# Weighted sums of the last three key blocks for two heads at once, outputs scaled by ScalarE and added by GpSimd, in an attention layer between two feed-forward halves

## The chip, the cores and the metric

The kernel runs on all 8 cores of one Trainium2 chip. Each core computes a quarter of the queries of one of the two batch entries. The cores don't talk to each other. The time is that of the slowest core, in device microseconds (us); the time before is the median of three runs.

A core has five engines, each of which works through its own list of instructions in order and waits on semaphores that others raise: TensorE (PE in the profile; its weight loads are PEld), VectorE (DVE), ScalarE (ACT), GpSimd (POOL) and SyncE (SP), which here only issues transfers.

## What is computed

A block of three parts on x of 2 x 1024 x 128, f32: half a feed-forward step, attention, and half a feed-forward step again.

```python
x = x + 0.5 * ffn(layernorm(x), W_r, W_k, W_v, mu_r, mu_k)
x = x + attn(layernorm(x), wq, bq, wk, bk, wv, bv, wo, bo)
x = x + 0.5 * ffn(layernorm(x), W_r, W_k, W_v, mu_r, mu_k)

# attn: 16 heads of 64, rotary positions on q and k, causal
scores = jnp.einsum('bhqd,bhkd->bhqk', q, k)
scores = jnp.where(causal[None, None], -jnp.inf, scores)
attn = jax.nn.softmax(scores / math.sqrt(DK), axis=-1)
out = jnp.einsum('bhqk,bhkd->bhqd', attn, v)
return out.transpose(0, 2, 1, 3).reshape(Bx, Sx, H * DV) @ wo.T + bo

# ffn: x_prev is x one token earlier
r = jax.nn.sigmoid(xr @ W_r.T)
k_act = jnp.square(jax.nn.relu(xk @ W_k.T))
out = r * (k_act @ W_v.T)
```

## The kernel before, in words

**Tiling.** A core has 1024 keys in 8 blocks of 128 and 264 queries (8 pieces of 33; one of a piece is a halo for the feed-forward step). Since attention is causal, key block b meets only the last 264 - 33b queries. The eight block results of a head lie in three score banks of PSUM ("parts"): blocks 0 and 1, blocks 2, 4 and 3, blocks 5, 7 and 6. The queries also come as three tiles of 88.

**A head.** `first_scores(h, part)` (line 905) multiplies keys KS and queries QS and adds the causal mask by matmuls with an identity. `begin_max` (ScalarE) and `maximum` (VectorE) take the column-wise maximum over the blocks; `transpose_max` (TensorE), `reduce_max` (VectorE), `max_rows` (TensorE) and `shift_rows` (VectorE) turn it into a row of shifts in QB. `second_scores(h)` (line 930) adds the low parts of the product and that shift. `exponentials(h)` (ScalarE) writes three parts to PT. `weigh_tokens(h, parts)` (line 965) multiplies them with the normalized tokens XN, so the weighted sums of tokens stand in one bank (Y_BANK); `copy_weighted` (ScalarE) copies them to Y; `project_out(h)` (line 983) multiplies them with the head's product of value and output weights, three tiles of 88x130, into PROJ_BANK; the 129th column is the softmax denominator. `add_output(h)` (VectorE, line 731) takes its reciprocal and adds the scaled tiles to XQ, one instruction a tile.

**Keys and queries** of four heads are made in three units (Q, K, K): `project` (TensorE, two halves), `products` (VectorE), `rotate` (GpSimd: two sums, then two remainders), `round_unit` (ScalarE, between the sums and the remainders). The first six units are made ahead of the heads; units of groups 2 and 3 are made at h = 1, 2, 3 and 5, 6, 7 (`UNIT_AT`). GpSimd and ScalarE work on the unit of step h - 1 in their iteration h.

**What sets the order.** Each engine's program is written out by hand as one loop over h. TensorE runs `second_scores(h)`, the weighing of head h - 1, `first_scores` of heads h + 1 and h + 2, and `project_out(h - 2)`. An instruction that waits holds up everything behind it on its engine. The arrays are kept in rings: two slots for PT and Y, five for keys, eight for queries, five score banks.

## Time and profile before

| | |
|---|---|
| time, median of 3 runs | 181.19 us (180.35 to 181.95) |
| the profiled execution, its own time | 182.71 us |
| its span on the slowest core (core 2) | 180.8 us; the other cores 173.5 to 176.5 |
| TensorE busy | 152.9 us (85%), 992 matmul instructions |
| weight loads | 132.4 us (73%) |
| VectorE busy | 117.1 us (65%), 344 |
| ScalarE busy | 61.9 us (34%), 139 |
| GpSimd busy | 66.5 us (37%), 82 |

The span has three stretches. Up to about 80 us the first feed-forward half, the projections of eight heads and the loading of keys run, with gaps on each engine. From there to about 160 us stands the loop over heads, in which TensorE is busy in nine tenths or more of every slice at full granted clock. The end is the last outputs and the second feed-forward half. In the rows a time is counted from the start of the span; a group of instructions on one line is merged into one row with its count. The ends of matmuls are modelled and overlap, so the time from the start of one group to the start of the next says how long a group holds TensorE.

### The profile page before, as it was taken

The numbers are of one execution on the slowest core, as the hardware profiler recorded it, in microseconds if no ns is written. First come the engines' busy times: TensorE is split into PE (matmuls) and PEld (weight loads), VectorE is DVE, ScalarE is ACT, GpSimd is POOL, SyncE is SP. The second block draws the span as 40 slices with busy tenths as digits, with TensorE's granted clock in tenths as the row PEclk, the third lists the DMA queues.
The fourth block names the chain that finished last, engine by engine and source line by source line (L and its number), as shares of the span: only waits on it lengthen the run. The fifth ranks groups of instructions, "written<-read, shape, count | busy, mean of one in ns | idle before, by whom it ended". The sixth has DMA issues, their size and how long they took to land.

```text
span 180.8 us, 3016 instructions; the slowest of 8 cores (173.5 to 180.8 us)
## 1 busy us (share of the span) xinstructions
PE 152.9 (85%) x992; PEld 132.4 (73%) x992; DVE 117.1 (65%) x344; ACT 61.9 (34%) x139; POOL 66.5 (37%) x82
## 2 busy tenths in 40 slices
PE   0079946988875578999999999999999999999891
PEld 0063735977532466998999999999999999998561
DVE  1661595818967387457897889896777666744432
ACT  3046120250341345413434613535444233334011
POOL 5330575261958526430559630828500000000100
PEclk9999996555999555569999999999999999999999
DMA  3999940000259997559988699975696920000001
GB/s 82 196 234 187 399 144 5 0 0 0 68 125 229 228 223 153 153 129 234 226 195 220 134 231 221 224 189 141 144 202 148 207 44 4 0 0 4 0 0 30
DMA packets 12852, 24.21 MB, mean 134 GB/s; under 512 B 2731, under 2 KB 8982, under 8 KB 12453
## 3 DMA queue, kind: packets, MB, share of 16 engines
q1 hardware_dynamic: 12837, 24.02, 57.6%
q8 instruction: 8, 0.13, 0.3%
q14 instruction: 7, 0.06, 0.1%
HBM read 8.93 MB, written 2.43 MB: 63 GB/s over the span
## 4 chain that ended last, share of the span: by engine, by line
PE 69%; DVE 13%; DMA 7%; SPq 3%; issue 3%; POOL 3%; ACT 1%; DVEq 0%
PE PS L978 22%; PE PS L940 8%; PE PS L916 7%; PE PS L995 6%; PE PS L902 5%; PE PS L872 4%; PE PS L956 3%; DVE X L650 3%; DMA X<-in_x 3%; DMA KS<-parts_k 3%; DVE early L712 2%; DVE rt L688 2%; PE PS L822 2%; PE PS L816 2%; PE PS L962 2%
## 5 line engine op out<-in xcount | busy, mean ns | idle before, releaser
L978 PE MATMUL PS<-early,XN 128*128 128x264 f32 (+7 forms) x256 | 47.1, 320 | 0.0
L712 DVE TENSOR_TENSOR early<-PS,early 128x231 f32<-128x231 f32 (+6 forms) x112 | 32.8, 293 | 13.0 <-PE PS L927 5.8
L978 PEld LDWEIGHTS PS<-early,XN 128*128 128x128 f32 x256 | 38.7, 196 | 2.0
L916 PE MATMUL PS<-QS,KS 128*128 128x264 f32 (+7 forms) x128 | 28.7, 330 | 3.1 <-DMA KS<-parts_k 3.1
L451 POOL TENSOR_TENSOR rt<-rt 128x512 f32<-128x512 f32 (+1 forms) x22 | 23.3, 1082 | 19.4 <-DVE rt L688 19.4
L562 ACT ACTIVATE early<-PS 128x496 f32<-128x496 f32 (+1 forms) x48 | 21.0, 502 | 15.2 <-PE PS L940 15.2
L916 PEld LDWEIGHTS PS<-QS,KS 128*128 128x128 f32 x128 | 22.3, 216 | 3.7 <-issue 3.5
L688 DVE SCALAR_TENSOR_TENSOR rt<-PS,b_all,rope_k 128x512 f32<-128x512 f32 x32 | 22.2, 743 | 1.9 <-PE PS L902 1.6
L455 POOL TENSOR_TENSOR parts_k<-rt,parts_k 128x512 f32<-128x512 f32 x14 | 17.5, 1273 | 8.8 <-ACT parts_k L545 8.8
L553 ACT ACTIVATE early<-PS 128x264 f32<-128x264 f32 x16 | 6.3, 391 | 41.1 <-PE PS L927 41.1
L940 PE MATMUL PS<-QB,KB 67*128 67x264 f32 (+7 forms) x128 | 18.8, 292 | 0.4 <-DVE QB L727 0.4
L940 PEld LDWEIGHTS PS<-QB,KB 67*128 67x128 f32 x128 | 17.3, 208 | 0.6 <-issue 0.6
L902 PE MATMUL PS<-xs,ws 128*128 128x512 f32 x48 | 15.3, 444 | 1.5 <-DVE rt L688 1.5
L995 PE MATMUL PS<-VO,Y 128*88 128x130 f32 x96 | 15.4, 284 | 0.8 <-ACT Y L569 0.5
L470 POOL TENSOR_TENSOR var_eps<-mv,eps 88x3 f32<-88x3 f32 x1 | 0.2, 190 | 42.0 <-DVE mv L788 42.0
L717 DVE TENSOR_REDUCE neg_max<-PS 88x3 f32<-88x384 f32 x16 | 8.8, 552 | 8.8 <-PE PS L956 8.8
L742 DVE SCALAR_TENSOR_TENSOR XQ<-PS,recip,XQ 88x128 f32<-88x128 f32 x48 | 13.8, 341 | 1.0 <-POOL XQ L466 0.5
L816 PE MATMUL PS<-ident,XN 128*128 128x128 f32 (+2 forms) x18 | 4.7, 414 | 9.8 <-DVE XN L611 9.6
L902 PEld LDWEIGHTS PS<-xs,ws 128*128 128x128 f32 x48 | 9.1, 211 | 3.9 <-DVE rt L688 2.6
L995 PEld LDWEIGHTS PS<-VO,Y 128*88 128x88 f32 x96 | 11.0, 158 | 1.2 <-issue 0.6
L927 PE MATMUL PS<-mask_bf,ident_bf 128*128 128x66 bf16 (+3 forms) x80 | 11.2, 208 | 0.0
L816 PEld LDWEIGHTS PS<-ident,XN 128*128 128x128 f32 (+2 forms) x18 | 3.4, 215 | 10.5 <-issue 7.9
(104 smaller groups left out, 208.0 us busy)
## 6 DMA issues: line engine op xcount, KB each, us to landing
KS<-parts_k SPq DMA_DIRECT2D x64, 128.0 KB, 3.9
KB<-parts_k SPq DMA_DIRECT2D x32, 128.0 KB, 3.7
q_scratch<-parts_q SPq DMA_DIRECT2D x16, 132.0 KB, 2.5
QS<-q_scratch SPq DMA_DIRECT2D x8, 264.0 KB, 4.0
rope_k<-in_rope_k SPq DMA_DIRECT2D x1, 2048.0 KB, 18.7
QB<-q_scratch SPq DMA_DIRECT2D x4, 264.0 KB, 4.9
rt<-in_w SPq DMA_DIRECT2D x1, 1024.0 KB, 7.8
rope_q<-in_rope_q SPq DMA_DIRECT2D x1, 528.0 KB, 13.0
```

The source lines that it names most:

```text
L451: pool.tensor_tensor(place[:, 2 * half, :], place[:, 2 * half, :], place[:, 3 - 2 * half, :], ALU.add).then_inc(sums_ready, 1)
L455: pool.tensor_tensor(unit_parts(g, u, 2 + half), place[:, 2 * half, :], unit_parts(g, u, half), ALU.subtract).then_inc(part_rests_ready, 1)
L562: act.activation(PT[:, h % 2, PART_START[part]:PART_START[part] + n], PS[:, bank_of(h, part), 0:n], ACT.Exp).then_inc(exps_ready, 1)
L688: dve.scalar_tensor_tensor(out=rt[:, n % 2, 2 * half + k, cols], in0=PS[:, fill_bank(fill), cols], scalar=b_all[:, g, what:what + 1], in1= ...
L712: dve.tensor_tensor(place, PS[:, bank_of(h, part), start:start + cols_of(b)], place, ALU.max).then_inc(max_steps, 1)
L742: dve.scalar_tensor_tensor(out=XQ[:, t, :], in0=bank[:, t, 0:E], scalar=recip[:, h % 2, t:t + 1], in1=XQ[:, t, :], op0=ALU.mult, op1=ALU.a ...
L816: done = pe.transpose(PS[:, g, k * P:k * P + width], XN[rows, t, :], ident[rows, 0:width])
L902: done = pe.matmul(place, weights[:, a, :], tokens[:, b, :], start=(n == 0), stop=(n == 2))
L916: pe.matmul(bank[:, start:start + cols_of(b) + extra(b)], KS[:, slot, b * P:(b + 1) * P], QS[:, h % Q_RING, b * PITCH - extra(b):], start= ...
L940: done = pe.matmul(bank[:, start:start + cols_of(b) + extra(b)], KB[:, slot, b * P:(b + 1) * P], QB[:, h % Q_RING, b * PITCH - extra(b):], ...
L978: done = pe.matmul(PS[:, Y_BANK, b * PITCH:NQ], XN[:, b, :], PT[:, h % 2, col:col + cols_of(b)], start=(b == 0), stop=(b == PARTS[2][-1][0]))
L995: done = pe.matmul(PS[0:QT, out_bank(h), t * OUT_PITCH:(t + 1) * OUT_PITCH], Y[:, h % 2, t * QT:(t + 1) * QT], VO[:, h, :], start=True, st ...
```

## The change

It touches six places of the loop over heads.

- **Two heads at once.** Blocks 5 to 7 get a layout of their own (236 columns, in the order 5, 6, 7) in a ring PT_small of four slots. `weigh_tokens` weighs blocks 0 to 4 of a head; `weigh_pair(h)`, at the end of even steps, weighs blocks 5 to 7 of heads h - 1 and h in one matmul a block (and pass) into free columns of Y_BANK. `add_pair` (VectorE) adds these sums to the columns of both heads in Y, which gets four slots. Heads 14 and 15 are weighed one by one.
- **Scaling and adding.** VectorE still takes the reciprocal; `scale_output(h)` (ScalarE, three ACTIVATEs with a scale per partition) reads the output bank and writes to `scaled`, and `add_output(h)` on GpSimd adds it to XQ in one instruction. Only head 15 keeps the old way.
- **One head later.** `project_out(h - 3)` stands in step h, and waits for the scaling of head h - 4 instead of VectorE's additions.
- **TensorE's order** in a step is written anew, once for steps with a unit and once for steps without one.
- **ScalarE's order.** `exponentials`, `scale_output(h - 4)`, `round_unit`, `copy_weighted`, and `begin_max` last. Before it stood second.
- **Masks.** Strips of equal distance go in one matmul: four mask matmuls a head instead of five.

```diff
-PARTS = [[(0, 0), (1, 264)], [(2, 0), (4, 198), (3, 330)], [(5, 0), (7, 100), (6, 134)]]
+PARTS = [[(0, 0), (1, 264)], [(2, 0), (4, 198), (3, 330)], [(5, 0), (6, 102), (7, 202)]]
...
+SMALL_START = PITCH * PARTS[2][0][0]
+SMALL_COLS = NQ - SMALL_START
+SMALL_RING = 4
+PAIRED_HEADS = H - 2
+Y_RING = 4
...
         def out_bank(h):
-            return PROJ_BANK if h < H - 1 else MAX_BANK
+            return {H - 1: MAX_BANK, H - 3: 3}.get(h, PROJ_BANK)
...
+            def add_output(h):
+
+                pool.wait_ge(outputs_scaled, h + 1)
...
+                pool.tensor_tensor(XQ[:, :, :], XQ[:, :, :], scaled[:, h % 2, :, :],
+                                   ALU.add).then_inc(outputs_added, QTILES)
+
             for h in range(H):
+                if h >= 4:
+                    add_output(h - 4)
                 if h - 1 in UNIT_AT:
                     rotate(*UNIT_AT[h - 1])
...
+            def scale_output(h):
+
+                act.wait_ge(recips_ready, h + 1)
...
+                for t in range(QTILES):
+                    done = act.activation(scaled[:, h % 2, t, :], PS[0:QT, out_bank(h), t * OUT_PITCH:t * OUT_PITCH + E],
+                                          ACT.Copy, scale=recip[:, h % 2, t:t + 1])
+                done.then_inc(outputs_scaled, 1)
...
             for h in range(H):
                 exponentials(h)
+                if h >= 4:
+                    scale_output(h - 4)
+                if h - 1 in UNIT_AT:
+                    round_unit(*UNIT_AT[h - 1])
+                if h:
+                    copy_weighted(h - 1)
                 if h + 2 < H:
                     begin_max(h + 2)
...
-                if h - 1 in UNIT_AT:
-                    round_unit(*UNIT_AT[h - 1])
-                if h:
-                    copy_weighted(h - 1)
                 if h == H - 1:
 
                     act.activation(warm[:, :], eps[0:1, 0:1], ACT.Sigmoid)
+            for h in range(H - 4, H - 1):
+                scale_output(h)
             copy_weighted(H - 1)
...
+            def add_pair(h):
+
+                dve.wait_ge(pair_ready, h // 2 + 1)
+                dve.wait_ge(weighted_copied, h + 1)
+                place = Y[:, (h - 1) % Y_RING:(h - 1) % Y_RING + 2, SMALL_START:NQ]
+                dve.tensor_tensor(place, pair_sums(), place, ALU.add).then_inc(pair_added, 1)
...
-                if h + 2 < H:
+                if h + 2 < H and h in UNIT_AT:
                     maximum(h + 2, 0)
                 if h + 1 < H:
                     shift_rows(h + 1)
+                if h + 2 < H and h not in UNIT_AT:
+                    maximum(h + 2, 0)
+                if h and h % 2 == 0:
+                    add_pair(h - 1)
...
+            def weigh_pair(h):
+
+                pe.wait_ge(exps_ready, score_no(h, 2) + 1)
                 pe.wait_ge(weighted_copied, h + 1)
...
+                    done = pe.matmul(pair_sums()[:, :, b * PITCH - SMALL_START:], XN[:, b, :],
+                                     PT_small[:, slot:slot + 2, col:col + cols_of(b)],
+                                     start=False, stop=(b == PARTS[2][-1][0]), skip_group_check=True)
...
+            def project_out(h):
+                if h < PAIRED_HEADS:
+                    pe.wait_ge(pair_added, h // 2 + 1)
...
+                elif out_bank(h) == PROJ_BANK and h:
+                    pe.wait_ge(outputs_scaled, h if h < PAIRED_HEADS else PAIRED_HEADS - 1)
...
+            for h in range(H - 1):
                 second_scores(h)
                 if h in UNIT_AT:
                     project(*UNIT_AT[h], 0, h)
+                    weigh_tokens(h - 1, 0)
+                    first_scores(h + 1, 2)
+                    project(*UNIT_AT[h], 1, h)
+                    weigh_tokens(h - 1, 1)
+                    first_scores(h + 2, 0)
+                    transpose_max(h + 1)
+                    max_rows(h + 1)
+                    first_scores(h + 2, 1)
+                    if h % 2 == 0:
+                        weigh_pair(h - 1)
+                    if h >= 3:
+                        project_out(h - 3)
+                    continue
...
+            second_scores(H - 1)
+            weigh_tokens(H - 2, 0)
+            project_out(H - 4)
+            weigh_tokens(H - 2, 1)
+            weigh_tokens(H - 2, 2)
+            project_out(H - 3)
+            weigh_tokens(H - 1, 0)
+            project_out(H - 2)
+            weigh_tokens(H - 1, 1)
+            weigh_tokens(H - 1, 2)
+            project_out(H - 1)
```

**TensorE, the middle of a step without a unit.** Before (L956 transposes, L978 weighing, L995 outputs, L962 `max_rows`, L916 `first_scores`, L927 masks), from the transposes on:

```order
L956 MATMUL PS<-ident,early 88x128 [waits products_ready,aux_ready,max_steps]
L956 MATMUL PS<-ident,early 88x128 x2
L978 MATMUL PS<-early,XN 128x99 [waits exps_ready]
L978 MATMUL PS<-early,XN 128x33
L978 MATMUL PS<-early,XN 128x66
L995 MATMUL PS<-VO,Y 88x130 [waits outputs_added,products_ready,weighted_copied]
L962 MATMUL PS<-ident,neg_max 3x88 [waits max_reduced]
```

In the changed program (L1075 outputs, L1016 transposes, L1043 weighing, L1022 `max_rows`), from the outputs on:

```order
L1043 MATMUL PS<-early,XN 128x231 [waits exps_ready]
L1075 MATMUL PS<-VO,Y 88x130 [waits outputs_scaled,products_ready,pair_added]
L1075 MATMUL PS<-VO,Y 88x130 x2
L1016 MATMUL PS<-ident,early 88x128 [waits products_ready,aux_ready,max_steps]
L1016 MATMUL PS<-ident,early 88x128 x2
L1043 MATMUL PS<-early,XN 128x198 [waits exps_ready]
L1043 MATMUL PS<-early,XN 128x132
L1043 MATMUL PS<-early,XN 128x165
L1022 MATMUL PS<-ident,neg_max 3x88 [waits max_reduced]
```

All three output tiles moved ahead of the transposes, with a wait for ScalarE's scaling, and blocks 2 to 4 stand where blocks 5 to 7 stood.

**ScalarE in step 4** (a unit of step 3 is rounded here). Before (L562 exponentials, L553 `begin_max`, L545 rounding, L569 copy of the weighted sums):

```order
L562 ACTIVATE early<-PS 128x496 [waits weighted_ready,shifted] x2
L562 ACTIVATE early<-PS 128x200 [waits weighted_ready,shifted]
L553 ACTIVATE early<-PS 128x264 [waits max_transposed,scores_ready]
L545 ACTIVATE parts_k<-rt 128x512 [waits sums_ready] x2
L569 ACTIVATE Y<-PS 128x264 [waits outputs_ready,weighted_ready]
```

In the changed program (L597 exponentials, L608 scaling, L574 rounding, L616 copy, L582 `begin_max`):

```order
L597 ACTIVATE early<-PS 128x496 [waits weighted_ready,shifted] x2
L597 ACTIVATE PT_small<-PS 128x236 [waits pair_ready,weighted_ready,shifted]
L608 ACTIVATE X<-PS,recip 88x128 [waits x1_stored,recips_ready]
L608 ACTIVATE X<-PS,recip 88x128 x2
L574 ACTIVATE parts_k<-rt 128x512 [waits sums_ready] x2
L616 ACTIVATE Y<-PS 128x264 [waits weighted_ready]
L582 ACTIVATE early<-PS 128x264 [waits max_transposed,scores_ready]
```

The scaling of head 0 stands between the exponentials and the rounding, and `begin_max` has moved from ahead of the rounding to the end.

**GpSimd in the same place.** In the changed program, from the rotation of the unit of step 2 to that of step 3 (L466 sums, L470 remainders, L483 the addition of an output; before, the rows L451 and L455 of the two units follow each other with nothing between):

```order
L466 TENSOR_TENSOR rt<-rt 128x512 [waits products_ready] x2
L470 TENSOR_TENSOR parts_k<-rt,parts_k 128x512 [waits part_heads_ready] x2
L483 TENSOR_TENSOR XQ<-XQ,X 88x384 [waits xq_ready,outputs_scaled]
L466 TENSOR_TENSOR rt<-rt 128x512 [waits products_ready] x2
L470 TENSOR_TENSOR parts_k<-rt,parts_k 128x512 [waits part_heads_ready] x2
```

An addition that waits for ScalarE's scaling now stands ahead of the sums that ScalarE's rounding waits for.

## Rows read from the trace of the kernel before

**Rows 1.** Timeline, step 10 on TensorE, ScalarE's exponentials: start us, us, engine, line
```profile
132.91 1.07 PE L940 MATMUL PS<-QB,KB 67*128 67x264 f32 x8
133.42 1.29 ACT L562 ACTIVATE early<-PS 128x496 f32<-128x496 f32 x3 [1.06 <-PE PS L940]
133.81 1.08 PE L978 MATMUL PS<-early,XN 128*128 128x264 f32 x4
134.56 0.58 PE L916 MATMUL PS<-QS,KS 128*128 128x100 f32 x3
...
135.06 1.09 PE L978 MATMUL PS<-early,XN 128*128 128x198 f32 x6
135.87 0.51 PE L916 MATMUL PS<-QS,KS 128*128 128x264 f32 x2
...
136.26 0.51 PE L956 MATMUL PS<-ident,early 128*88 128x128 f32 x3
136.60 0.78 PE L978 MATMUL PS<-early,XN 128*128 128x99 f32 x6
137.22 0.41 PE L995 MATMUL PS<-VO,Y 128*88 128x130 f32 x2
...
137.49 0.55 PE L916 MATMUL PS<-QS,KS 128*128 128x198 f32 x3
...
137.95 0.66 PE L995 MATMUL PS<-VO,Y 128*88 128x130 f32 x4
138.36 0.47 PE L940 MATMUL PS<-QB,KB 67*128 67x264 f32 x2
```

**Rows 2.** Groups by shape: busy us, mean ns of one, idle time before
```profile
L742 DVE SCALAR_TENSOR_TENSOR XQ<-PS,recip,XQ 88x128 f32<-88x128 f32 x48 | 13.8, 341 | 1.0 <-POOL XQ L466 0.5
...
L545 ACT ACTIVATE parts_k<-rt 128x512 fp32r<-128x512 f32 x14 | 8.2, 624 | 3.8 <-POOL rt L451 3.8
...
L466 POOL TENSOR_TENSOR XQ<-XQ,bo 88x384 f32<-88x384 f32 x1 | 1.0, 1001 | 0.0
...
L526 ACT ACTIVATE xq<-PS 128x128 fp32r<-128x128 f32 x2 | 0.6, 278 | 0.6 <-PE PS L816 0.5
```

**Rows 3.** Timeline, step 4: GpSimd's sums, ScalarE's rounding and copy
```profile
97.57 2.49 POOL L451 TENSOR_TENSOR rt<-rt 128x512 f32<-128x512 f32 x2
...
99.99 1.14 ACT L545 ACTIVATE parts_k<-rt 128x512 fp32r<-128x512 f32 x2
...
101.03 0.38 ACT L569 ACTIVATE Y<-PS 128x264 f32<-128x264 f32 x1
```

**Rows 4.** Timeline, step 6 (with a K unit), from its start to the next step
```profile
107.96 1.07 PE L940 MATMUL PS<-QB,KB 67*128 67x264 f32 x8
...
112.69 0.51 PE L956 MATMUL PS<-ident,early 128*88 128x128 f32 x3
...
113.71 0.38 DVE L712 TENSOR_TENSOR early<-PS,early 128x231 f32<-128x231 f32 x1
...
113.85 0.24 PE L962 MATMUL PS<-ident,neg_max 88*3 88x88 f32 x1
...
114.13 0.42 DVE L727 TENSOR_TENSOR QB<-PS,tile_of 3x264 fp32r<-3x264 f32 x1
...
114.97 0.57 PE L940 MATMUL PS<-QB,KB 67*128 67x264 f32 x3
```

**Rows 5.** Timeline, the end: last `second_scores`, Sigmoid table, last copy, last outputs
```profile
159.95 1.06 PE L940 MATMUL PS<-QB,KB 67*128 67x264 f32 x8 [0.15 <-DVE QB L727]
...
163.84 1.28 ACT L588 ACT_TABLE_LOAD   x1
...
167.70 0.39 ACT L569 ACTIVATE Y<-PS 128x264 f32<-128x264 f32 x1 [2.37 <-PE PS L978]
...
168.15 0.90 PE L995 MATMUL PS<-VO,Y 128*88 128x130 f32 x6 [0.48 <-ACT Y L569]
```

**Rows 6.** Stretches: length, busy PE, PEld, DVE, ACT, POOL, clock, DMA share, GB/s
```profile
58.00:60.00 2.00, 0.00 (x0) 0.00 (x0) 0.00 (x0) 0.00 (x0) 2.00 (x2) 0.81 1.09 246
```

More of the change, by code:

```diff
@@ L761, in _ @@
             for h in range(H):
[L762 to L763 removed]
+                if h >= 4:
+                    add_output(h - 4)
                 if h in UNIT_AT:
@@ L775, in _ @@
                     shift_rows(h + 1)
+                if h + 2 < H and h not in UNIT_AT:
+                    maximum(h + 2, 0)
+                if h and h % 2 == 0:
+                    add_pair(h - 1)
                 if h + 2 < H:
                     maximum(h + 2, 1)
-            for h in range(H - 3, H):
+            for h in range(H - 4, H):
                 add_output(h)
@@ L918, in first_scores @@
                               skip_group_check=True)
[L919 to L927 removed]
+                for count, start, distance in STRIPS[part]:
+                    begin = bank_of(h, part) * CHUNK + start
+                    strips = banks[:, begin:begin + count * distance].rearrange("p (c n) -> p c n", c=count)
+                    done = pe.matmul(strips[:, :, 0:PITCH], ident_bf[:, :],
+                                     mask_bf[:, 1:1 + PITCH].unsqueeze(1).to_broadcast([P, count, PITCH]),
+                                     start=False, stop=False, skip_group_check=True)
                 done.then_inc(scores_ready, 1)
@@ L1024, in _ @@
             first_scores(1, 1)
-            for h in range(H):
+            for h in range(H - 1):
                 second_scores(h)
@@ L1037, in _ @@
+                if h >= 3:
+                    project_out(h - 3)
+                transpose_max(h + 1)
+                if h:
+                    weigh_tokens(h - 1, 1)
+                max_rows(h + 1)
                 if h + 2 < H:
                     first_scores(h + 2, 0)
-                if h + 1 < H:
-                    transpose_max(h + 1)
-                if h:
-                    weigh_tokens(h - 1, (2,))
-                begun = h >= 2 and h not in UNIT_AT
-                if begun:
-                    project_out(h - 2, range(1))
@@ L1046, in _ @@
-                if h + 1 < H:
-                    max_rows(h + 1)
-                if h + 2 < H:
-                    first_scores(h + 2, 1)
-                if h >= 2:
-                    project_out(h - 2, range(begun, QTILES))
-            weigh_tokens(H - 1, (0,))
+                    first_scores(h + 2, 1)
+                if h and h % 2 == 0:
+                    weigh_pair(h - 1)
+            second_scores(H - 1)
+            weigh_tokens(H - 2, 0)
+            project_out(H - 4)
+            weigh_tokens(H - 2, 1)
```

130 lines of the change are left out of this document (72 added, 58 removed).

## The prediction

> **What bounds the kernel now.** I read the spans by core first, then the busy slices, then the timeline of the slowest core step by step. "Step h" is one pass of TensorE's loop over heads. A step is short (h = 0, 4, 8 to 14) or long (h = 1, 2, 3, 5, 6, 7, with a projection unit in it). Times with a plus are counted from the first `second_scores` matmul of the step.
>
> In a short step TensorE runs its groups one behind the other with no idle time noted, and the step is their sum: 132.91 to 138.36, 5.45 us [rows 1]. It reads as `second_scores` 0.90, blocks 0 and 1 0.75, `first_scores` part 2 with its mask strips 0.50, blocks 2 to 4 0.81, `first_scores` part 0 0.39, transposes 0.34, blocks 5 to 7 0.62, outputs and `max_rows` 0.27, `first_scores` part 1 0.46, the rest of the outputs 0.41 [rows 1]. A long step takes 107.96 to 114.97, 7.01 us, and VectorE is nearly as late as TensorE in it: `max_rows` at +5.89 follows 1.16 after the transposes began, and 0.96 of that used to be filled by the transposes and blocks 5 to 7 [rows 1, 4]. ScalarE and GpSimd have slack. So removing TensorE work pays in full in short steps, unless TensorE then waits for another engine.
>
> **What is taken away.** Blocks 5 to 7 are six passes per head (the f32 matmul runs in two), 0.62 us, 0.103 each although they are 99, 66 and 33 columns wide. Blocks 2 to 4 (495 columns) take 0.81, that is 1.64 ns a column [rows 1]. For two heads at once the widths are 198, 132 and 66: 330 columns at 1.64 ns are 0.54, and two narrow passes at 0.103 are 0.21, together **0.75** instead of 1.24. Bounds: all columns at 1.64 ns, 0.65; no gain at all, 1.24. Seven pairs save 3.4 us. One mask matmul a head goes too, a few hundredths, which I leave out. VectorE loses 45 scaled additions (341 ns each, [rows 2]) and gets seven additions of 198 columns, at most 0.38 each (231 columns, [rows 4]); such an addition lies beside the 0.90 of `second_scores`, and if it had no cover it would cost its 0.38 in seven steps. DMA issues are the same.
>
> **What is added on the path.** Head h-4 is scaled by ScalarE in step h, behind the exponentials of step h, and TensorE's `project_out(h-3)`, which writes the same bank, waits for it. The exponentials run from +0.51 to +1.80 [rows 1]; 36 more columns make it +1.83. The trace has no ScalarE read of 128 columns with a per-partition scale. Bounds for one: the plain copy of 128 columns, 278 ns [rows 2], and the copy of 264 columns, 0.38 [rows 3]. I take the 341 ns of VectorE's scaled read of the same 88x128 operand, nearest in shape and operands [rows 2]. Two ScalarE operations in a row overlap by 0.11 (2 x 0.624 against 1.14, [rows 2, 3]), so three take 0.81 (0.62 to 0.92). They end at +2.64, and 0.06 later TensorE goes on (167.70 + 0.39 against 168.15, [rows 5]): +2.70.
>
> The Trainium skill, page "ScalarE: Activation LUTs", section "What ACT_TABLE_LOAD costs", has each pointer operand add about 93 ns to an ACTIVATE, by which I estimate 0.39 for one and 0.97 for three, and a total of 13.6 us in place of the 11.8 below; no run here shows it yet.
>
> *Short steps 9 to 14.* TensorE reaches `project_out` at 0.90 + 0.75 + 0.50 = +2.15 and waits 0.55. The rest follows without a gap: outputs 0.68 to +3.38, `max_rows` 1.16 after the transposes began at +4.54, where TensorE arrives at +4.53, and the shifted rows at +4.54 + 0.28 + 0.42 + 0.15 = +5.39 [rows 4, 5] where TensorE needs them at 5.45 - 0.62 + 0.55 = 5.38. So an odd step takes 5.38 (-0.07), and an even one, with the pair, 6.13 (+0.68). Three of each: **+1.8**.
>
> *Steps 4 and 8.* GpSimd has the addition of head h-4 ahead of the unit's rotation. It starts at +2.70, takes 1.00 (same shape, [rows 2]), and the two rotary sums take 2.49 [rows 3], to +6.19. ScalarE rounds the second half at +6.25, is free 0.52 later [rows 3], and only then copies the weighted sums, which stood behind the rounding in the program before too, but then the sums began in time: +6.77 to +7.15. The pair on TensorE waits for that copy (same PSUM bank), from +5.38 to +7.21, and takes 0.75: 7.96 against 5.45, twice: **+5.0**.
>
> *Step 7.* The same delay, but what waits is `begin_max`, now behind the copy: +7.04 to +7.43. VectorE's next maximum follows it and in a long step stands ahead of `shift_rows`: 0.06 + 0.42 + 0.42 + 0.15 more [rows 4, 5], 8.48 against 7.01: **+1.5**.
>
> *Other long steps.* TensorE now has nothing between the transposes and `max_rows`, so the 0.62 saved becomes waiting for VectorE. Odd ones stay as they are. Step 6 gets the pair: 5.89 + 0.03 + 0.46 + 0.75 + 0.68 = 7.81, **+0.8**; step 2 has lost an output, **+0.1**. Step 0 loses `first_scores` as cover for its maximum, an estimate of **+0.4** [rows 1].
>
> *End.* From the last `second_scores` to the last `project_out` it is 8.20 now [rows 5]. After: 0.90 + 0.75, wait to +2.70, `project_out(12)` 0.68, blocks 2 to 7 1.43 to +4.81, `project_out(13)` 0.68, blocks 0 and 1 0.75 to +6.24. ScalarE copies at +5.0 to +5.4, then has the Sigmoid table load of 1.28 [rows 5], to +6.7, and scales head 12 only behind it, to +7.5; TensorE goes on at +7.57: 0.68, 1.43, 0.2 and 0.45 to the last output, 10.33: **+2.1**.
>
> Sum: 1.8 + 5.0 + 1.5 + 0.8 + 0.1 + 0.4 + 2.1 = **11.7**, rounded terms; 11.8 unrounded. The profiled execution stood at 182.71, 1.5 above the median of the runs, since one core was late in the first 60 us; the steps have the same length on the other cores. So I add to the median: 181.2 + 11.8 = **193.0 us** (194.5 for the profiled one).
>
> Own bounds: the scaling counts eleven times on the path (steps 4, 7 to 14, twice in the end), -0.19 to +0.12 each; the pair seven times, -0.10 to +0.49 each. That is 190.2 to 197.7.
>
> **Rivals.** *Faster:* ScalarE and GpSimd keep up and only the 3.4 us remain: 177.8. It decides only where three scalings end by +2.09, in 0.26 us together, less than one plain copy of 128 columns, and where the addition on GpSimd does not start behind them. Against it speaks each row above.
>
> *Slower, but mildly:* the addition and rotary sums start earlier than I read, or the copy in steps 4 and 8 and `begin_max` in step 7 come ahead of the rounding. Then the 6.5 us of these three steps shrink to the 0.55 and the pairs of the other short steps, 2 x 0.68: 187.9. The instruction order speaks against it: both engines work strictly down their rows.
>
> *TensorE's clock falls:* between 58 and 60 us TensorE stood still for the whole stretch and the granted clock went from full to half in it (0.81 on average, [rows 6]); in steps 4 and 8 it would stand still for 1.8 us. One short step at half clock costs its 4.8 us of matmuls again: 198 or more.
> The Trainium skill, page "TensorE: Matmul & The Clock Gate", Part 1, says that the throttled clock is the default and activity releases it; the row agrees, with 2.00 us idle, and 1.8 is near it.
>
> **How the numbers follow.** Forecast 0.64, mild 0.14, clock 0.14, faster 0.04, about the same (several terms small at once) 0.04. The range 187 to 199 takes in the forecast with its bounds, most of the mild case and the cheaper half of the clock's. About 1% is what a measurement of this kernel can tell from no change. Faster by more 0.04, within 0.04, slower by more 0.92.
>
> **What would show it.** In the profile after: TensorE idle 0.5 to 0.6 ahead of `project_out` in each of steps 9 to 14, released by ScalarE's scaling; 1.8 ahead of the pair in steps 4 and 8, released by the copy to Y; 1.4 ahead of `second_scores(8)`, released by VectorE; 0.8 ahead of `max_rows` in long steps; 1.3 ahead of `project_out(14)`. Pairs of 0.75, short steps of 5.4 and 6.1. It would be wrong if TensorE shows no idle time at `project_out`, if GpSimd's sums of steps 4, 7 and 8 begin before +3, or if the granted clock leaves full speed after 85 us.

## The result, and the profile after

The changed kernel takes **197.21 us** (median of 4 runs, 196.97 to 198.25) beside 181.49 for the kernel before (4 runs, 180.35 to 181.95): ratio 1.090, 95% interval 1.083 to 1.097. It is 15.7 us slower; the forecast was 11.8 slower, 193.0 us, with a range of 187 to 199. In some executions of any of these kernels the cores of one die show a lower granted clock than the others and run longer; the ratios, and the times in the table of experiments, leave these out.

The page of the profile after (span; busy us, share and instructions of each engine; granted clock of TensorE in 40 slices; then groups with busy us, mean ns of one, and idle time before them with its releaser):

```profile
span 195.2 us, 2953 instructions; the slowest of 8 cores (191.4 to 195.2 us)
...
PE 154.4 (79%) x934; PEld 129.8 (66%) x934; DVE 107.4 (55%) x306; ACT 74.3 (38%) x184; POOL 81.1 (42%) x97
...
PEclk9999985558995555899999999958999999999999
...
L483 POOL TENSOR_TENSOR XQ<-XQ,X 88x384 f32<-88x384 f32 x15 | 14.9, 996 | 56.2 <-ACT X L608 39.5
...
L1075 PE MATMUL PS<-VO,Y 128*88 128x130 f32 x96 | 14.6, 290 | 5.7 <-ACT X L608 5.2
...
L608 ACT ACTIVATE X<-PS,recip 88x128 f32<-88x128 f32 x45 | 12.9, 362 | 0.8 <-DVE recip L795 0.5
```

TensorE has no less busy time than before, although it issues 58 matmuls fewer; it waits 5.2 us for ScalarE's scaling ahead of `project_out` (L1075), and its clock, which before stood at full speed from 80 us to the end of the loop, shows a dip there now (the 5 and 8 in slices 27 and 28). VectorE was relieved (117.1 to 107.4 us); what that relief bought is tried below.

Step 10 of the timeline after, which answers to [rows 1] (start us, us, engine, line, operation; in brackets the idle time before it and its releaser):

```profile
141.35 1.06 PE L1000 MATMUL PS<-QB,KB 67*128 67x264 f32 x8
...
142.80 0.38 ACT L597 ACTIVATE PT_small<-PS 128x236 f32<-128x236 f32 x1
...
143.06 0.17 DVE L795 RECIPROCAL recip<-PS 88x3 f32<-88x3 f32 x1
143.26 0.87 ACT L608 ACTIVATE X<-PS,recip 88x128 f32<-88x128 f32 x3
...
144.28 0.87 PE L1075 MATMUL PS<-VO,Y 128*88 128x130 f32 x6 [0.57 <-ACT X L608]
144.98 0.49 PE L1016 MATMUL PS<-ident,early 128*88 128x128 f32 x3
...
146.16 0.24 PE L1022 MATMUL PS<-ident,neg_max 88*3 88x88 f32 x1
...
147.03 0.98 PE L1055 MATMUL PS<-PT_small,XN 128*128 128x198 f32 x6
...
147.82 1.05 PE L1000 MATMUL PS<-QB,KB 67*128 67x264 f32 x8
```

The three scalings take 0.87, TensorE goes on 0.15 behind them, at +2.93, and the pair holds it for 0.79 (147.03 to 147.82). The step takes 6.47.

Step 4, which answers to [rows 3]:

```profile
96.22 1.05 PE L1000 MATMUL PS<-QB,KB 67*128 67x264 f32 x8
...
98.93 0.99 POOL L483 TENSOR_TENSOR XQ<-XQ,X 88x384 f32<-88x384 f32 x1 [4.74 <-issue]
...
99.88 2.49 POOL L466 TENSOR_TENSOR rt<-rt 128x512 f32<-128x512 f32 x2
...
102.41 0.63 ACT L574 ACTIVATE parts_k<-rt 128x512 fp32r<-128x512 f32 x1 [0.60 <-POOL rt L466]
102.94 0.37 ACT L616 ACTIVATE Y<-PS 128x264 f32<-128x264 f32 x1
...
103.46 0.97 PE L1055 MATMUL PS<-PT_small,XN 128*128 128x198 f32 x6 [1.61 <-ACT Y L616]
...
104.24 0.96 PE L1000 MATMUL PS<-QB,KB 67*128 67x264 f32 x7
```

It is the forecast queue, row by row: the addition at +2.71, the sums at +3.66, the second rounding at +6.19, the copy at +6.72, the pair at +7.24, the next step at +8.02. In step 7 `begin_max` stands at the same place of the queue, and VectorE's maximum waits 1.69 for it ahead of `shift_rows`:

```profile
124.86 0.88 PE L1075 MATMUL PS<-VO,Y 128*88 128x130 f32 x6
...
126.01 0.40 DVE L763 TENSOR_TENSOR early<-PS,early 128x231 f32<-128x231 f32 x1 [1.69 <-ACT early L582]
126.44 0.42 DVE L778 TENSOR_TENSOR QB<-PS,tile_of 3x264 fp32r<-3x264 f32 x1
...
127.01 1.86 PE L1000 MATMUL PS<-QB,KB 67*128 67x264 f32 x8 [1.26 <-DVE QB L778]
```

There `second_scores(8)` takes 1.86 in place of 1.05. The stretches around it (length, busy us of PE, PEld, DVE, ACT, POOL, granted clock, DMA share, GB/s), as in [rows 6]:

```profile
124.00:126.00 2.00, 1.37 (x12) 1.14 (x12) 0.32 (x1) 1.39 (x4) 2.00 (x3) 1.00 0.55 143
126.00:128.00 2.00, 0.99 (x5) 1.02 (x6) 1.86 (x6) 0.21 (x1) 1.13 (x1) 0.71 1.06 230
128.00:130.00 2.00, 2.00 (x9) 1.79 (x9) 0.03 (x1) 2.00 (x6) 0.00 (x0) 0.50 0.19 33
```

The granted clock fell from full to half (2.4 to 1.2 GHz) where TensorE had stood still for 1.26 us. Last, the end, as in [rows 5]:

```profile
171.68 1.05 PE L1000 MATMUL PS<-QB,KB 67*128 67x264 f32 x8
...
176.74 0.39 ACT L616 ACTIVATE Y<-PS 128x264 f32<-128x264 f32 x1 [2.48 <-PE PS L1043]
177.15 1.28 ACT L637 ACT_TABLE_LOAD   x1
178.44 0.20 ACT L637 ACTIVATE warm<-eps 1x1 f32<-1x1 f32 x1
178.55 1.59 ACT L608 ACTIVATE X<-PS,recip 88x128 f32<-88x128 f32 x6
...
179.53 0.87 PE L1075 MATMUL PS<-VO,Y 128*88 128x130 f32 x6 [1.19 <-ACT X L608]
...
182.32 0.90 PE L1075 MATMUL PS<-VO,Y 128*88 128x130 f32 x6 [0.48 <-ACT Y L616]
```

The last output begins at +10.64 (before: +8.20).

### The profile page after: what moved, and what is told of

Read it like the earlier page. It is cut to its first block, busy times and chain, and to the rows that moved or that the text cites. A ratio compares the mean times of both kernels' runs of the same rounds, so it can differ in the third digit from the quotient of the medians.

```text
span 195.2 us, 2953 instructions; the slowest of 8 cores (191.4 to 195.2 us)
## 1 busy us (share of the span) xinstructions
PE 154.4 (79%) x934; PEld 129.8 (66%) x934; DVE 107.4 (55%) x306; ACT 74.3 (38%) x184; POOL 81.1 (42%) x97
## 4 chain that ended last, share of the span: by engine, by line
PE 44%; DVE 17%; issue 13%; ACT 7%; POOL 6%; DMA 6%; SPq 6%; DVEq 0%; ACTq 0%
PE PS L1043 8%; PE PS L1075 5%; DVE early L763 4%; PE PS L1000 4%; DVE rt L739 4%; PE PS L979 4%; PE PS L935 4%; POOL rt L466 3%; ACT X L608 3%; SPq L373 3%; DVE X L701 3%; PE PS L965 3%; DMA KS<-parts_k 3%; PE PS L1055 3%; DMA X<-in_x 2%
## 5 line engine op out<-in xcount | busy, mean ns | idle before, releaser
L483 POOL TENSOR_TENSOR XQ<-XQ,X 88x384 f32<-88x384 f32 x15 | 14.9, 996 | 56.2 <-ACT X L608 39.5
L1043 PE MATMUL PS<-early,XN 128*128 128x264 f32 (+4 forms) x160 | 37.0, 354 | 0.0
L979 PE MATMUL PS<-QS,KS 128*128 128x264 f32 (+7 forms) x128 | 27.9, 334 | 3.7 <-DMA KS<-parts_k 3.7
L466 POOL TENSOR_TENSOR rt<-rt 128x512 f32<-128x512 f32 (+1 forms) x22 | 23.3, 1079 | 16.4 <-DVE rt L739 16.4
L1043 PEld LDWEIGHTS PS<-early,XN 128*128 128x128 f32 x160 | 26.4, 201 | 1.5
L597 ACT ACTIVATE early<-PS 128x496 f32<-128x496 f32 x32 | 17.3, 582 | 20.3 <-PE PS L1000 20.2
L470 POOL TENSOR_TENSOR parts_k<-rt,parts_k 128x512 f32<-128x512 f32 x14 | 17.5, 1272 | 5.7 <-ACT parts_k L574 5.7
L1000 PEld LDWEIGHTS PS<-QB,KB 67*128 67x128 f32 x128 | 18.2, 217 | 1.8 <-issue 1.8
L1075 PE MATMUL PS<-VO,Y 128*88 128x130 f32 x96 | 14.6, 290 | 5.7 <-ACT X L608 5.2
L1075 PEld LDWEIGHTS PS<-VO,Y 128*88 128x88 f32 x96 | 11.6, 164 | 8.9 <-issue 8.2
L616 ACT ACTIVATE Y<-PS 128x264 f32<-128x264 f32 x16 | 6.2, 387 | 26.2 <-PE PS L1043 26.2
L608 ACT ACTIVATE X<-PS,recip 88x128 f32<-88x128 f32 x45 | 12.9, 362 | 0.8 <-DVE recip L795 0.5
L574 ACT ACTIVATE parts_k<-rt 128x512 fp32r<-128x512 f32 x14 | 8.5, 629 | 11.8 <-POOL rt L466 11.8
L985 PE MATMUL PS<-mask_bf,ident_bf 128*128 128x66 bf16 (+1 forms) x64 | 11.1, 215 | 0.0
```

Source lines behind the costliest of these rows:

```text
L466: pool.tensor_tensor(place[:, 2 * half, :], place[:, 2 * half, :], place[:, 3 - 2 * half, :], ALU.add).then_inc(sums_ready, 1)
L470: pool.tensor_tensor(unit_parts(g, u, 2 + half), place[:, 2 * half, :], unit_parts(g, u, half), ALU.subtract).then_inc(part_rests_ready, 1)
L483: pool.tensor_tensor(XQ[:, :, :], XQ[:, :, :], scaled[:, h % 2, :, :], ALU.add).then_inc(outputs_added, QTILES)
L597: act.activation(place, PS[:, bank_of(h, part), 0:n], ACT.Exp).then_inc(exps_ready, 1)
L608: done = act.activation(scaled[:, h % 2, t, :], PS[0:QT, out_bank(h), t * OUT_PITCH:t * OUT_PITCH + E], ACT.Copy, scale=recip[:, h % 2, t: ...
L979: pe.matmul(bank[:, start:start + cols_of(b) + extra(b)], KS[:, slot, b * P:(b + 1) * P], QS[:, h % Q_RING, b * PITCH - extra(b):], start= ...
```

## Experiments

The steps repeat on all cores to 0.04 us where the clock is full; the start of step 0 (59 to 67 us after the span's start, by core and execution) and steps 1 and 2, partly at half clock, do not, and they move the medians by a microsecond or two whatever the kernel. So beside each time stand lengths from the start of one step's first `second_scores` row to the next, on one core of each profile, and "end", from the last `second_scores` to the end of the span.

| kernel | us, ratio to before (95% interval) | step 4 | 7 | 8 | 9, 10 | 3 to 14 | end |
|---|---|---|---|---|---|---|---|
| before | 181.5 (181.7 to 182.1 beside the later runs), 1 | 5.47 | 7.02 | 5.45 | 5.46, 5.46 | 70.84 | 20.90 |
| changed | 197.21, 1.090 (1.083 to 1.097) | 8.01 | 8.50 | 8.87 | 5.47, 6.47 | 82.43 | 23.50 |
| gpsimd_sums_first | 189.98, 1.044 (1.036 to 1.051) | 6.26 | 6.97 | 6.26 | 5.47, 6.47 | 76.56 | 23.34 |
| round_last | 191.93, 1.055 (1.049 to 1.061) | 6.26 | 6.97 | 6.27 | 5.48, 6.47 | 76.57 | 23.49 |
| scale_after_first_exp | 190.47, 1.049 (1.042 to 1.057) | 7.30 | 7.84 | 7.37 | 4.91, 5.70 | 75.27 | 22.63 |
| table_load_last | 195.04, 1.073 (1.065 to 1.081) | 8.02 | 8.51 | 8.91 | 5.48, 6.47 | 82.53 | 22.12 |
| fill_before_step8 | 196.44 (two runs), 1.082 (1.067 to 1.098) | 8.03 | 8.50 | 8.01 | 5.47, 6.47 | 81.59 | 23.49 |
| vector_adds_again | 187.75, 1.034 (1.028 to 1.041) | 5.70 | 6.99 | 5.69 | 5.43, 6.46 | 75.13 | 21.16 |
| reciprocal_early | 196.79 (one run) | 8.02 | 8.49 | 8.96 | 5.47, 6.26 | 81.78 | 23.50 |
| three_repairs | 183.26, 1.010 (1.001 to 1.019) | 5.70 | 6.99 | 5.70 | 4.91, 5.70 | 71.13 | 21.36 |
| repairs_and_covers | 182.08, 1.001 (0.996 to 1.006) | 5.69 | 7.00 | 5.68 | 4.91, 5.70 | 70.21 | 21.03 |
| covers_without_pair | 187.01, 1.028 (1.018 to 1.038) | 5.47 | 7.62 | 5.47 | 5.86, 5.47 | 74.30 | 20.91 |
| unit_ahead | 179.79, 0.988 (0.982 to 0.995) | 6.28 | 5.82 | 5.83 | 5.03, 5.70 | 69.19 | 20.91 |

(For scale_after_first_exp the core is the one whose clock stays full in the loop. The changed kernel's core has half clock in most of step 8; where its clock is full, step 8 takes 8.01. The kernels down to table_load_last, and reciprocal_early, move one thing each in the changed kernel.)

### The queue in steps 4, 7 and 8, undone from either side

```diff
@@ GpSimd: gpsimd_sums_first
-                if h >= 4:
-                    add_output(h - 4)
                 if h - 1 in UNIT_AT:
                     rotate(*UNIT_AT[h - 1])
+                if h >= 4:
+                    add_output(h - 4)
```

> GpSimd takes the rotary sums of a unit ahead of the addition of a scaled output; nothing else is moved. Order theory (what costs in steps 4, 7 and 8 is that sums, rounding, copy and begin_max stand in one queue behind the late scaling): the sums start when GpSimd is free of the remainders, the wait of TensorE at the pair in steps 4 and 8 goes (8.0 to 6.3 us each, the wait at project_out stays), step 7 goes from 8.5 to 7.0, and the granted clock stays full after 85 us on all cores, since the 1.3 us stillness before step 8 is gone: about 5 us of waits and 0.9 of clock, 191.3 us. Rival, amount of work (ScalarE and GpSimd are simply busier, wherever the addition stands): at most 1 us less, 196 or more. Rival, clock on its own account (the fall comes from the thinner work of TensorE and not from that stillness): the waits go, the fall to half stays on most cores, 192.2.

```diff
@@ ScalarE: round_last
-                if h - 1 in UNIT_AT:
-                    round_unit(*UNIT_AT[h - 1])
                 if h:
                     copy_weighted(h - 1)
                 if h + 2 < H:
                     begin_max(h + 2)
+                if h - 1 in UNIT_AT:
+                    round_unit(*UNIT_AT[h - 1])
```

> ScalarE copies the weighted sums and begins the maximum ahead of the rounding of a unit; GpSimd still adds the output ahead of the rotary sums, so these stay as late as in the changed kernel. Order theory: the pair and begin_max no longer stand behind the late sums, so steps 4 and 8 take 6.3 and step 7 takes 7.0, 191.3 us, although the rotary sums still start 3.7 us into step 4; the second rounding ends past the end of step 4 and delays the exponentials of step 5 by some 0.8, which TensorE does not feel before first_scores. Rival, lateness of GpSimd itself (what hurts is that the unit's keys come late, not what stands behind the rounding): no gain, 197. Rival, amount of work: 196 or more.

Both give steps of 6.26, 6.97 and 6.26, on all eight cores, as the order theory had it (6.3, 7.0, 6.3), and no core's clock falls in steps 3 to 14. Their medians, 189.98 and 191.93, lie on both sides of the forecast 191.3, with steps 3 to 14 alike to 0.01 in the two profiles: the 2 us between them should lie ahead of step 3, which is argued and not shown. Step 4 of round_last:

```profile
99.63 2.49 POOL L466 TENSOR_TENSOR rt<-rt 128x512 f32<-128x512 f32 x2
...
100.77 0.39 ACT L616 ACTIVATE Y<-PS 128x264 f32<-128x264 f32 x1 [2.22 <-PE PS L1043]
...
101.43 0.98 PE L1055 MATMUL PS<-PT_small,XN 128*128 128x198 f32 x6
101.47 1.32 ACT L574 ACTIVATE parts_k<-rt 128x512 fp32r<-128x512 f32 x2
```

GpSimd's sums are as late as in the changed kernel (step 4 begins at 95.96, so +3.67), but the copy no longer stands behind the rounding that waits for them, and the pair starts without a wait. So the lateness of GpSimd costs nothing in itself; what was queued behind it cost 1.75, 1.53 and 1.75 us. The amount of work on the two engines, which both kernels leave as it was, is not the cause.

### The scaling in short steps

```diff
@@ ScalarE, in exponentials(h)
                     act.activation(place, PS[:, bank_of(h, part), 0:n], ACT.Exp).then_inc(exps_ready, 1)
+                    if part == 0 and h >= 4:
+                        scale_output(h - 4)
...
                 exponentials(h)
-                if h >= 4:
-                    scale_output(h - 4)
@@ VectorE (this alone is reciprocal_early)
-                if h >= 4:
+                if h >= 4 and h - 1 in UNIT_AT:
                     add_output(h - 4)
...
                     reduce_max(h + 1)
+                if 4 <= h < H - 1 and h not in UNIT_AT:
+                    add_output(h - 3)
```

> ScalarE scales the output behind the first of the three exponentials, and in steps without a unit VectorE takes the reciprocal a step earlier, ahead of shift_rows. Order theory: the scaling ends at about +2.0 in a short step instead of +2.6 to +2.8, TensorE reaches project_out at +2.15 without a wait, transposes at +2.83, max_rows at +4.0; steps 9, 11, 13 take 4.9 (now 5.5 to 5.6) and 10, 12, 14 take 5.7 (now 6.3 to 6.5), and the sums of steps 4, 7 and 8 start 0.65 earlier: 4.2 + 2.0 less, 191.0 us, the clock perhaps still falling. Rival, VectorE's maxima bound the short steps (the transposes wait for them at +2.8 to +3.2 anyway): 0.1 a step and 2 us in steps 4, 7, 8, so 194.5 to 195. Rival, amount of work on ScalarE: 196 or more.

```profile
132.11 0.86 ACT L610 ACTIVATE X<-PS,recip 88x128 f32<-88x128 f32 x3
...
133.32 0.83 PE L1077 MATMUL PS<-VO,Y 128*88 128x130 f32 x6
```

In this step 10 (core 7, begun at 131.11) the scaling begins at +1.00 and TensorE takes the outputs at +2.21 without a wait. Steps 9 to 13 come to 4.91 and 5.70 and step 14 to 5.55, against 4.9 and 5.7 expected, and steps 4, 7 and 8 shorten by 0.65 to 0.7; VectorE's maxima do not hold the short steps. So what these lost at `project_out` was 0.56 in odd and 0.77 in even ones. In this kernel the clock falls on seven cores: in step 8 on three (8.96 on two of them, 7.37, as at full clock, on the third) and in step 9 (6.55) on four. TensorE still stands still for 0.62 ahead of `second_scores(8)` and, where the clock is full, for 1.54 ahead of the pair in step 8.

> Only VectorE's part of the earlier scaling: in steps without a unit the reciprocal stands a step earlier, ahead of shift_rows; ScalarE still scales behind all three exponentials. It tells what held the scaling in even steps of the changed kernel (begun at +1.91 there, at +1.71 in odd ones). Reciprocal theory: in even steps it was VectorE's reciprocal, behind four maxima; steps 10, 12, 14 take 6.26 in place of 6.47 (the last 6.1 for 6.32), step 11 takes 5.47 in place of 5.60, steps 9 and 13 stay at 5.47: about 0.7 us in all, and the rest of the difference between even and odd steps is the pair's 0.79. Rival, the exponentials or the pair itself start later in even steps: no step changes.

```profile
140.78 1.05 PE L1002 MATMUL PS<-QB,KB 67*128 67x264 f32 x8
...
142.48 0.88 ACT L608 ACTIVATE X<-PS,recip 88x128 f32<-88x128 f32 x3
...
143.50 0.87 PE L1077 MATMUL PS<-VO,Y 128*88 128x130 f32 x6 [0.36 <-ACT X L608]
...
147.04 0.65 PE L1002 MATMUL PS<-QB,KB 67*128 67x264 f32 x4
```

Step 10 of reciprocal_early: the scaling begins at +1.70, not +1.91, and the step takes 6.26; all six expected lengths are met. So in even steps the scaling waited for VectorE's reciprocal, which stood behind four maxima. (In odd steps as many stand ahead of it, but the first of them runs beside the pair, before the step begins.)

### The table load

```diff
@@ ScalarE: table_load_last
-                if h == H - 1:
-
-                    act.activation(warm[:, :], eps[0:1, 0:1], ACT.Sigmoid)
...
             copy_weighted(H - 1)
+            act.activation(warm[:, :], eps[0:1, 0:1], ACT.Sigmoid)
```

> ScalarE loads the Sigmoid table behind its last copy of weighted sums instead of ahead of the scaling of head 12. Order theory: the wait of TensorE ahead of project_out(14), 1.19 us, goes, and nothing else takes its place: 196.0 us. Rival (the end is bound by GpSimd's and VectorE's additions, or the load now delays the last half's first copy): no gain, 197.2.

```profile
176.52 0.83 PE L1073 MATMUL PS<-VO,Y 128*88 128x130 f32 x6
...
179.22 1.28 ACT L638 ACT_TABLE_LOAD   x1
```

`project_out(14)` no longer waits, and the end goes from 23.50 to 22.12, 1.38 less; the load now lies in ScalarE's 5 us of idle time behind the last copy. The median, 1.0 below the forecast, holds differences of the front too.

### Does the stillness bring the clock down?

```diff
@@ TensorE, in project_out(h), ahead of its three matmuls: fill_before_step8
+                if h == 4:
+                    pe.wait_ge(filler_set, 1)
+                    keep_busy(5, PROJ_BANK)
```

> Five matmuls of 512 bf16 columns (about 0.22 us each by the profile's filler rows) run on TensorE ahead of project_out(4) at the end of step 7, on zeros and into the output bank, which project_out then overwrites. They lie inside the time in which TensorE waited for VectorE, 1.26 us before step 8, so nothing else moves. Stillness theory (the clock falls because TensorE stands still there): step 8 takes 8.0 on all cores instead of 8.9 on most, and the granted clock there is full; a fall may remain at the other stillness, 1.6 us ahead of the pair in steps 4 and 8: 196.3 us. Rival, clock on its own account: the fall stays in step 8 on most cores, 197.2.

```profile
123.42 1.24 PE L885 MATMUL PS<-filler 128*128 128x512 bf16 x5
...
124.50 0.83 PE L1078 MATMUL PS<-VO,Y 128*88 128x130 f32 x6
...
125.56 1.05 PE L1000 MATMUL PS<-QB,KB 67*128 67x264 f32 x8 [0.24 <-DVE QB L778]
```

```profile
124.00:126.00 2.00, 1.76 (x14) 1.32 (x12) 1.34 (x4) 0.46 (x2) 1.70 (x2) 1.00 1.09 263
126.00:128.00 2.00, 1.92 (x15) 1.49 (x13) 1.02 (x5) 1.93 (x6) 0.00 (x0) 1.00 0.56 109
```

With all but 0.24 of the 1.26 us filled, `second_scores(8)` takes 1.05, and step 8 takes 8.01 or 8.02 on all eight cores, none of them below full clock; in the changed kernel it took 8.87 to 8.95 on five of them. In the three profiles that leave the end of step 7 as the change made it (the changed kernel, table_load_last, reciprocal_early) the clock falls there or in step 8 on 21 of 24 cores, so chance is an unlikely rival. The stillness theory holds for this place. The time (196.44 beside 196.3 expected) is of two runs, 195.60 and 197.28, too few to show 0.9 us. The 1.6 us stillness ahead of the pair is still there in steps 4 and 8, and no clock fell behind it in this profile.

### One part undone: VectorE adds again

```diff
@@ vector_adds_again: add_output on VectorE as before; scale_output and GpSimd's add_output left out
-                if h < H - 1:
-                    return
                 dve.wait_ge(recips_ready, h + 1)
...
-                    pe.wait_ge(outputs_scaled, h if h < PAIRED_HEADS else PAIRED_HEADS - 1)
+                    pe.wait_ge(outputs_added, QTILES * (h if h < PAIRED_HEADS else PAIRED_HEADS - 1))
```

> One part of the change undone: VectorE scales and adds the outputs as before (three scaled additions of 0.34 a head), ScalarE and GpSimd have none of it; the pairs, the order of TensorE, the order of ScalarE and the head's delay stay. Order theory: GpSimd's sums are in time again, so steps 4, 7 and 8 take 5.7 to 6.3, 7.0 and 5.7 to 6.3; in steps 9 to 14 the additions end about where the scalings ended (+2.6), so these stay at 5.4 and 6.4; the end loses the wait behind the table load; no fall of the clock: 188.5 us. Rival, VectorE was what bounds (the change helped it, and giving the 15 us back to it costs): 197 or more.

187.75, 0.75 below the forecast: 9.5 us of the 15.7 go with this one part. Steps 9 to 14 stay as they were (5.43 and 6.46), since VectorE's additions end where ScalarE's scalings ended: giving VectorE its work back costs nothing there.

### Repairs together, covers, and the pair's worth

three_repairs puts gpsimd_sums_first, scale_after_first_exp and table_load_last together.

> Three repairs together: GpSimd's sums ahead of its addition, the scaling behind the first exponential with an early reciprocal, the table load last. Order theory: the gains add up where they are in different places and overlap in steps 4 and 8, which take 5.7: the loop is 93.8 (before 93.2, changed kernel 104.9), the end 21.2 to 21.3 (before 20.9, changed kernel 23.4), the clock stays full: 183.0 us. Rival (gains of one repair are taken by the next wait, VectorE's maxima or the copy for the pair, in the same steps): 185 to 187.

The loop and the end are as expected (93.58 and 21.36 on one core), and so is the time, 183.26. repairs_and_covers adds (each call is taken out of its old place):

```diff
@@ TensorE, steps with a unit (and round_last on ScalarE)
                     transpose_max(h + 1)
+                    if h % 2 == 0:
+                        weigh_pair(h - 1)
+                    elif h >= 3:
+                        project_out(h - 3)
                     max_rows(h + 1)
                     first_scores(h + 2, 1)
...
@@ TensorE, steps without a unit
+                if h == 0:
+                    first_scores(h + 2, 0)
                 transpose_max(h + 1)
@@ TensorE, the end
-            project_out(H - 4)
             weigh_tokens(H - 2, 1)
             weigh_tokens(H - 2, 2)
+            project_out(H - 4)
```

> The three repairs, and TensorE's order changed so that something lies between the transposes and max_rows again: the pair in steps 2 and 6, project_out in steps 3, 5 and 7, first_scores(2, 0) in step 0 (there ahead of the transposes); ScalarE copies ahead of the rounding; in the end project_out(12) behind the weighing of head 14. Order theory: step 0 5.9 (now 6.6), step 2 6.7 (7.1), step 6 7.0 (7.8), steps 3, 5, 7 0.25 less each, end 20.9: 180.2 us, about 1% under the kernel before. Rival (in long steps VectorE's chain of products and maxima, not TensorE, sets the step, so covers bring only step 0 and the end): 182.

Step 0 comes to 5.90, step 2 to 6.8 where its clock is full, step 6 to 7.09 (7.78), step 5 to 6.05 (6.33), the end to 21.03. Steps 3 and 7 stay at 7.0: there `project_out` itself waits for VectorE's last product, and `max_rows` comes behind it (step 3):

```profile
93.20 0.87 PE L1075 MATMUL PS<-VO,Y 128*88 128x130 f32 x6 [0.27 <-DVE rt L737]
...
93.91 0.24 PE L1022 MATMUL PS<-ident,neg_max 88*3 88x88 f32 x1
```

So the rival holds for steps 3 and 7, and the order theory for 0, 2, 5, 6 and the end. The time, 182.08, is the rival's and not the 180.2 expected, and cannot be told from before.

> The kernel with repairs and covers, without the pairs: blocks 5 to 7 of each head are weighed by themselves in every step (six narrow matmul passes), ahead of max_rows, and VectorE adds nothing to Y; in odd long steps project_out stands at the end again. It prices the pair where nothing waits. Price of the prediction (0.75 to 0.79 for two heads against 2 x 0.62): steps 9, 11, 13 go from 4.9 to 5.5, steps 10, 12 from 5.7 to 5.5, step 14 from 5.55 to 5.2, steps 4 and 8 from 5.7 to 5.5; the loop 0.9 longer, some 0.45 per pair in short steps and nothing in long ones: 183.1 us beside 182.2. Rival, the pair saves nothing (narrow passes cost by count alone, and the addition to Y delays VectorE): the same time or less, 182 or below.

Steps 10 to 13 all take 5.47, as expected (14 too, where I had 5.2; why step 9 takes 5.86 is open), so the pair saves 2 x 5.47 - (4.91 + 5.70) = 0.33 us for two heads in short steps. But the long steps grew by 0.5 to 0.95, which I had not expected, and the total missed by 4 us (187.0 beside 183.1). Step 6 (106.58 to 114.19), in which only the pair is replaced, takes 7.61 for 7.09:

```profile
111.63 0.76 PE L1038 MATMUL PS<-PT_small,XN 128*128 128x99 f32 x6
...
112.42 0.39 ACT L618 ACTIVATE Y<-PS 128x264 f32<-128x264 f32 x1 [3.18 <-PE PS L1038]
...
112.71 0.39 ACT L582 ACTIVATE early<-PS 128x264 f32<-128x264 f32 x1
...
113.20 0.40 DVE L761 TENSOR_TENSOR early<-PS,early 128x231 f32<-128x231 f32 x1 [0.81 <-ACT early L582]
...
113.63 0.42 DVE L776 TENSOR_TENSOR QB<-PS,tile_of 3x264 fp32r<-3x264 f32 x1
```

The copy waits for the six passes, `begin_max` stands behind the copy, and VectorE's maximum behind that, ahead of `shift_rows`: step 7's fault once more, with another engine late. (In odd long steps `project_out` stands at the end again, as in three_repairs, where steps 3, 5 and 7 take 6.98, 6.33 and 6.99; by that its place explains at most 0.3 of the 0.90 in step 5 and none of the 0.95 and 0.62 in steps 3 and 7.) So in step 6 the pair's worth is that the copy comes earlier, which the prediction's price of matmul passes doesn't hold; for the other long steps this is not shown.

unit_ahead changes odd long steps of repairs_and_covers, against VectorE's chain (in these steps VectorE's first maximum goes behind `shift_rows` too, where it stands in short steps):

```diff
@@ TensorE
+                if h % 2 and h in UNIT_AT:
+                    project(*UNIT_AT[h], 0, h)
                 second_scores(h)
+                if h % 2 and h in UNIT_AT:
+                    weigh_tokens(h - 1, 0)
+                    first_scores(h + 1, 2)
+                    project(*UNIT_AT[h], 1, h)
+                    transpose_max(h + 1)
+                    weigh_tokens(h - 1, 1)
+                    max_rows(h + 1)
...
@@ VectorE
-                    products(*UNIT_AT[h], 1)
+                    products(*UNIT_AT[h], 1, slice(0, 1 if h % 2 else 2))
                 if h + 1 < H:
                     reduce_max(h + 1)
+                if h % 2 and h in UNIT_AT:
+                    products(*UNIT_AT[h], 1, slice(1, 2))
```

> The kernel with repairs and covers, and another order in odd long steps (1, 3, 5, 7): TensorE runs the unit's first half ahead of second_scores, transposes right behind the second half, and VectorE does one of the two products of the second half ahead of reduce_max and one behind it. Order theory (what bounds these steps is VectorE's chain of products and maxima ahead of max_rows): max_rows comes at about +5.1 in place of +6.1 and steps 3 and 7 take 6.4 (now 7.0), step 5 about 5.9 (now 6.05), step 1 is shorter only if its clock is full: 1.3 us less, 180.9 us, 0.7% under the kernel before. Rival (exponentials, pushed back by the unit's first half, or the later sums of GpSimd give it back in steps 4 and 8): 182 or more.

179.79, ratio 0.988 (0.982 to 0.995): 1.2% faster than the kernel before, a small difference whose interval leaves out 1. A step now begins with the unit's first half, 0.78 ahead of `second_scores`, so lengths go by two: steps 2 and 3 take 13.39 (13.85) and 6 and 7 take 13.68 (14.09), but 4 and 5 take 12.06 (11.74), and 8 and 9 another 0.27 more. So the order theory holds in part where it was meant (0.46 and 0.41 of 0.6 expected) and the rival in the steps behind, and little is left of it. From step 0 to the end of step 14 it is 90.75 beside 92.24, and 1.25 of these 1.49 us lie in steps 0 and 1, which run partly at half clock; why they gain was not tried, so that the time came out below the 180.9 expected is luck.

## Why the prediction was right, and where it was wrong

The direction, the mechanism and the largest terms held; one step of the working, on the even short steps, failed, several sizes were off, and one of its "wrong if" conditions, the clock, came true. Between the profiled executions the time rose by 14.3 us (182.71 to 196.97), and between the medians by 15.7: the profiled execution of before stood 1.2 above its median, as its late core had suggested, but the changed kernel's slowest core was late in the first part too (its step 0 began at 66.84, before at 66.76). The steps and the end on these two add up to 14.2, where the forecast had 11.7; the other 1.5 of the 15.7 between the medians are not in them, and no run shows what makes them. Step by step:

| | before | forecast | after |
|---|---|---|---|
| step 4 | 5.47 | 7.96 | 8.01 |
| step 6 | 7.01 | 7.81 | 7.78 |
| step 7 | 7.02 | 8.48 | 8.50 |
| step 8 | 5.45 | 7.96 | 8.87 |
| steps 9, 11, 13 | 5.46 | 5.38 | 5.47, 5.60, 5.47 |
| steps 10, 12, 14 | 5.46, 5.46, 5.22 | +0.68 each | 6.47, 6.46, 6.32 |
| step 0 | 5.91 | +0.4 | 6.60 |
| the end | 20.90 | +2.1 | 23.50 |

On the core profiled the waits stood where they were named, most of them a little shorter: 0.36 to 0.57 ahead of `project_out` (0.5 to 0.6 forecast), 1.61 ahead of the pair in step 4 (1.8), 1.26 ahead of `second_scores(8)` (1.4), 0.65 ahead of `max_rows` (0.8), 1.19 ahead of `project_out(14)` (1.3).

**Steps 4, 6 and 7** held within 0.05 us. The two kernels that undo the queue from either side show that its order is the cause in steps 4 and 7. In step 6 they change nothing; there the missing cover is the cause, by repairs_and_covers (7.09 beside 7.78 in three_repairs).

**The scaling** was sized by VectorE's 341 ns; ScalarE's own is 362 ns, three in 0.87 to 0.88 instead of 0.81. The Trainium skill, page "ScalarE: Activation LUTs", section "What ACT_TABLE_LOAD costs", by which I had estimated 0.39 and 0.97, comes out too high: the trace lies between that estimate and mine.

**Even short steps** are the step of the working that failed: "They end at +2.64, and 0.06 later TensorE goes on". In step 10 it was +2.78 and 0.15. I had taken the end of the exponentials as the start of the scaling and passed over VectorE, whose reciprocal is ahead of it: in even steps it stands behind four maxima and comes 0.2 late (reciprocal_early). With the pair's 0.79 in place of 0.75, and under 0.1 in the groups behind the release, this made +1.0 for steps 10 and 12, not +0.68, and +1.1 for step 14. In odd steps the release came at +2.7, as worked out (0.13 more in step 11, behind the addition to Y).

**The clock.** The forecast left it at full speed and gave the fall a chance of 0.14 as a rival of its own. It fell on seven of eight cores, but not where I had looked: not ahead of the pairs of steps 4 and 8 (one core, in step 5, after that), but behind the 1.26 us ahead of `second_scores(8)`. And it cost 0.9, not the 4.8 of a step's matmuls, because TensorE in step 8 would have waited for GpSimd's sums anyway: the slow matmuls filled the wait (on core 6, at full clock, TensorE stands still for 1.61 ahead of the pair of step 8, on core 5 not at all; on two cores the fall came within step 8 and the step still took 8.01). That the time stayed within the range owes something to this luck. Filling the stillness kept the clock up. That agrees with the Trainium skill, page "TensorE: Matmul & The Clock Gate", Part 1, by which the lower clock is the default and activity releases it.

**The end** missed by 0.5. The order was right (copy, load, scaling), and moving the load gave 1.4. Left out were the instruction for which the table is loaded (0.20 long, but the scaling begins 0.11 behind its start), the later release behind the scaling, and some 0.15 by which the odd-numbered cores' end is longer in both kernels (20.90 on core 2, 21.07 on core 5 before).

**Step 0** was an estimate, +0.4 for +0.7; giving `first_scores(2, 0)` back as cover brings 5.90.

**What was taken away** was worth less than its price: the pair saves 0.33 in short steps for two heads, not 0.49, and VectorE's relief nothing while the scaling stood where it did (vector_adds_again). The head's delay, the mask strips and TensorE's new order in short steps were not undone by themselves.
